# Two-layer transformer kernel: order of the logarithms, double-buffered rounded values, PSUM banks and residual sums in the feed-forward part

## The diff under test

The third group's logarithm moves behind the second load of Ln, its inverse root behind the second load of Exp, and parts of the norm are reordered on PE and DVE. Odd groups get a second pair of buffers for split gu. "Down" of the last group writes bank 4, and the transposes of the third group write bank 1. GpSimd makes the residual sums of groups 0 to 2 ahead of the first split of gu, and that of group 3 behind it. The table load of Sqrt moves behind the last splits, and the statistics of the third group ahead of the last residual addition.

```diff
+        gated_parts = ((gu_hi, gu_lo), (gu_hi2, gu_lo2))
+        def down_bank(j):
+            return 4 if j == GROUPS - 1 else 6
+        def final_bank(j):
+            return 1 if j == GROUPS - 2 else 7
...
                 def gated_low(J):
-                    after(pool, s_y2, J)
+                    after(pool, s_y2, J - 1)
+                    hi, lo = gated_parts[J % 2]
...
                 hn_low(1)
+                if l == DEPTH - 1:
+                    for j in range(GROUPS - 1):
+                        residual_sum(j)
                 for j in range(GROUPS):
-                    if l == DEPTH - 1 and j == GROUPS - 1:
-                        residual_sum(j)
                     gated_low(GROUPS * l + j)
-                    if l == DEPTH - 1 and j < GROUPS - 1:
-                        residual_sum(j)
+                    if l == DEPTH - 1 and j == 0:
+                        residual_sum(GROUPS - 1)
                     if j + 2 < GROUPS:
                         hn_low(j + 2)
...
+                    if l and t == 1:
+                        pe.wait_ge(s_xf, 2 * GROUPS * l)
...
                     if t == TILES + 1:
                         variance(1)
-                        variance(2)
...
                     if t == TILES + 1:
+                        variance(2)
                         centred(3)
...
-                pe.wait_ge(s_ln, len(FFN_NORM_PARTS) * l + 3)
+                pe.wait_ge(s_ln, len(FFN_NORM_PARTS) * l + 1)
...
-                        if j == 0 and c == 2:
+                        if j == 0 and c == 1:
                             pe.wait_ge(s_ln, len(FFN_NORM_PARTS) * (l + 1))
...
                 def down(j, J):
-                    after(pe, s_xf, 2 * J)
+                    if j == GROUPS - 1:
+                        pe.wait_ge(s_gu, 3 * J + 3)
+                    else:
+                        after(pe, s_xf, 2 * J)
...
+                        if l == DEPTH - 1 and j == GROUPS - 1 and c == len(CHUNKS) - 1:
+                            final_transposes(GROUPS - 2)
...
                 def gated_high(J, c):
-                    after(act, s_y2, J)
+                    after(act, s_y2, J - 1)
...
-                for j in range(3):
+                for j in range(2):
                     variance_log(j)
                 nc.scalar.preload_act_table(ACT.Exp)
                 inverse_root(0)
+                inverse_root(1)
                 square_centred(3)
+                hn_high(0)
                 square_centred(4)
-                inverse_root(1)
-                hn_high(0)
-                inverse_root(2)
                 nc.scalar.preload_act_table(ACT.Ln)
+                variance_log(2)
                 variance_log(3)
                 variance_log(4)
                 nc.scalar.preload_act_table(ACT.Exp)
+                inverse_root(2)
                 inverse_root(3)
...
                         gelu(J, 2)
-                        nc.scalar.preload_act_table(ACT.Sqrt)
...
+                    if j == GROUPS - 1:
+                        nc.scalar.preload_act_table(ACT.Sqrt)
...
-                save_centred(3)
-                save_centred(4)
...
                 times_rstd(0)
                 scale_shift(0)
+                save_centred(3)
+                first_low()
+                save_centred(4)
                 times_rstd(1)
-                first_low()
...
                     var_eps(2, slice(0, 8))
+                    final_stats(2)
+                    invert_std(2, slice(0, 8))
+                    final_bias(slice(0, 8))
                 residual2(GROUPS - 1, GROUPS * (l + 1) - 1)
-            invert_std(2, slice(0, 8))
-            final_bias(slice(0, 8))
-            final_stats(2)
             final_stats(3)
```

More of the change, by code:

```diff
@@ L102, in build @@
         big = sb("big", [P, 7 * 1024])
+        big_at = nc.sbuf_base - 4 * 7 * 1024
         pbuf = big[:, 0:2 * N].rearrange("p (u n) -> p u n", u=2)
@@ L126, in build @@
                                       for a, n in enumerate(("hn_hi", "hn_lo", "gu_hi", "gu_lo")))
+        width = len(CHUNKS) * GROUP
+        gu_hi2, gu_lo2 = (nc.alloc_sbuf_tensor_at(f"{n}", [P, width], R, offset=big_at + 4 * (4096 + width * a))
+                          for a, n in enumerate(("gu_hi2", "gu_lo2")))
+        gated_parts = ((gu_hi, gu_lo), (gu_hi2, gu_lo2))
         qt_hi = nc.alloc_sbuf_tensor_at("qt_hi", [P, N], R, offset=arena_at + 4 * N * 3)
@@ L471, in gated_low @@
                         pool.wait_ge(s_ghi, 3 * J + c + 1)
-                        g.tensor_tensor(gu_lo[0:m, part], gu[0:m, part], gu_hi[0:m, part].bitcast(F), ALU.subtract).then_inc(s_glo, 1)
+                        g.tensor_tensor(lo[0:m, part], gu[0:m, part], hi[0:m, part].bitcast(F), ALU.subtract).then_inc(s_glo, 1)
                 def residual_sum(j):
@@ L784, in down @@
                 def down(j, J):
-                    after(pe, s_xf, 2 * J)
+                    if j == GROUPS - 1:
+                        pe.wait_ge(s_gu, 3 * J + 3)
+                    else:
+                        after(pe, s_xf, 2 * J)
+                    hi, lo = gated_parts[J % 2]
                     for c, (o, m) in enumerate(CHUNKS):
                         part = slice(GROUP * c, GROUP * (c + 1))
+                        if l == DEPTH - 1 and j == GROUPS - 1 and c == len(CHUNKS) - 1:
+                            final_transposes(GROUPS - 2)
                         pe.wait_ge(s_glo, 3 * J + c + 1)
-                        ins = one_pass(ps[:, 6, :], (w2_hi[0:m, c, :], w2_lo[0:m, c, :]), (gu_hi[0:m, part], gu_lo[0:m, part]),
+                        ins = one_pass(ps[:, down_bank(j), :], (w2_hi[0:m, c, :], w2_lo[0:m, c, :]), (hi[0:m, part], lo[0:m, part]),
                                        c == 0, c == len(CHUNKS) - 1)
@@ L795, in final_transposes @@
                     pe.wait_ge(s_xf, 2 * (GROUPS * l + j + 1))
-                    after(pe, s_fcopy, j)
+                    if j != 2:
+                        after(pe, s_fcopy, min(j, 2))
                     for t in range(4):
-                        ins = tr(ps[:, 7, P * t:P * (t + 1)], fin[:, GROUP * j + P * t:GROUP * j + P * (t + 1)], ident[:])
+                        ins = tr(ps[:, final_bank(j), P * t:P * (t + 1)], fin[:, GROUP * j + P * t:GROUP * j + P * (t + 1)], ident[:])
                     ins.then_inc(s_ft, 1)
@@ L805, in _ @@
                         down(j - 1, GROUPS * l + j - 1)
-                    if l == DEPTH - 1 and j >= 2:
+                    if l == DEPTH - 1 and 2 <= j < GROUPS:
                         final_transposes(j - 2)
@@ L960, in gated_high @@
                     act.wait_ge(s_gu, 3 * J + c + 1)
-                    after(act, s_y2, J)
-                    act_fn(gu_hi[0:m, part], gu[0:m, part], ACT.Copy).then_inc(s_ghi, 1)
+                    after(act, s_y2, J - 1)
+                    act_fn(gated_parts[J % 2][0][0:m, part], gu[0:m, part], ACT.Copy).then_inc(s_ghi, 1)
                 def final_copy(j):
@@ L1006, in _ @@
                     act_fn(std[:, 0:8], std[:, 0:8], ACT.Sqrt).then_inc(s_sd, 1)
-                    final_copy(2)
             def final_norm(t):
-                act_fn(y_out[:, t, :], y_out[:, t, :], ACT.Identity, bias=std[:, t:t + 1], scale=rstd[:, t:t + 1]).then_inc(s_fa, 1)
+                source = ps[:, final_bank(2), P * (t % 4):P * (t % 4 + 1)] if t >= 8 else y_out[:, t, :]
+                act_fn(y_out[:, t, :], source, ACT.Identity, bias=std[:, t:t + 1], scale=rstd[:, t:t + 1]).then_inc(s_fa, 1)
             act.wait_ge(s_nmr, 1)
@@ L1122, in final_tile @@
             def final_tile(t):
-                return ps[:, 7, P * (t % 4):P * (t % 4 + 1)] if t >= 12 else y_out[:, t, :]
+                return ps[:, final_bank(t // 4), P * (t % 4):P * (t % 4 + 1)] if t >= 8 else y_out[:, t, :]
             def final_stats(j):
-                if j == 3:
+                if j >= 2:
                     dve.wait_ge(s_ft, j + 1)
@@ L1135, in final_stats, with final_bias @@
                     v.bn_aggr(mean_var[:, t, :], stats[:, t, :]).then_inc(s_ba, 1)
+            def final_bias(tiles):
+                v.scalar_tensor_tensor(std[:, tiles], mean_var[:, tiles, 0], -1.0, rstd[:, tiles], ALU.mult, ALU.mult).then_inc(s_nmr, 1)
             def final_norm(t):
@@ L1294, in residual2 @@
                         dve.wait_ge(s_fl, 3)
-                        v.scalar_tensor_tensor(fin[:, part], ps[:, 6, :], cols[:, l, 2:3], fin[:, part],
+                        v.scalar_tensor_tensor(fin[:, part], ps[:, down_bank(j), :], cols[:, l, 2:3], fin[:, part],
                                                ALU.add, ALU.add).then_inc(s_xf, 2)
@@ L1302, in residual2 @@
                         whole = slice(GROUP * j, GROUP * (j + 1))
-                        v.scalar_tensor_tensor(fin[a:b, whole] if l == DEPTH - 1 else xa[a:b, part], ps[a:b, 6, :], cols[a:b, l, 2:3],
```

(9 more changed lines are left out.)

## The computation

```
def _layer(x, wqkv, qs, ksc, wo, lg, lb, w1, b1, w2, b2):
    ...                                # windowed attention
    x = x + o @ wo
    h = shift_token(x)
    mu = h.mean(-1, keepdims=True)
    var = h.var(-1, keepdims=True)
    h = (h - mu) / jnp.sqrt(var + 1e-05) * lg + lb
    h = h @ w1 + b1
    a, g = jnp.split(h, 2, axis=-1)
    h = a * jax.nn.gelu(g, approximate=False)
    x = x + h @ w2 + b2
    return x
for l in range(DEPTH):                 # DEPTH = 2
    x = _layer(...)
...
x = _layernorm(x + _L0_ffn_ref(x, ...), axis=-1)
```

## Where the time went without the edit

| what | value |
|---|---|
| time, median of 3 | 525.23 us |
| profiled execution, its own time | 526.67 us |
| its span | 524.9 us |
| busy share of PE, PEld, DVE, ACT, POOL | 87%, 70%, 67%, 68%, 50% |
| granted TensorE clock, mean | 0.956 |
| ACT table loads in the norm of the second layer | start 473.48, 479.08, 481.23, 483.18 us; 1.28 us each |
| granted clock, 494 to 501 us | 1.00 |
| granted clock, 508 to 516 us | 0.57 |
| end of "down" of the last group to the end of the last norm | 514.9 to 521.6 us |
| VectorE multiplies for the last norm of the last four tiles | start 519.88 us |

### One profiled run, no edit

One profiled execution on the slowest core, in us unless ns is written; L12 is line 12 of the kernel. 1 busy time (PEld: TensorE's weight loads), 2 busy tenths in 40 slices (PEclk: granted clock), 3 DMA queues, 4 the chain that ended last, 5 costly groups with the idle time before them and its releaser, 6 DMA issues.

```text
span 524.9 us, 12235 instructions
## 1 busy us (share of the span) xinstructions
PE 455.8 (87%) x4284; PEld 365.9 (70%) x4284; DVE 349.6 (67%) x1117; ACT 356.9 (68%) x1001; POOL 263.9 (50%) x247
## 2 busy tenths in 40 slices
PE   6877889997997599999987998995799999987973
PEld 3555778886776588888864776774688888855652
DVE  2567544457899777777755464998677777645563
ACT  1433443342897888788886874996888887868664
POOL 6552340001235476666642465881866666550990
PEclk9889999998999999999999797999999999997996
DMA  8433400000232422222265000334122322210002
GB/s 248 142 87 60 83 0 1 1 2 0 81 127 97 148 84 83 81 84 82 82 155 88 0 2 20 121 121 125 39 87 87 83 82 83 84 41 0 0 2 81
DMA packets 42185, 37.71 MB, mean 72 GB/s; under 512 B 21986, under 2 KB 28428, under 8 KB 42124
## 3 DMA queue, kind: packets, MB, share of 16 engines
q1 hardware_dynamic: 42124, 36.92, 24.2%
HBM read 27.47 MB, written 9.44 MB: 70 GB/s over the span
## 4 chain that ended last, share of the span: by engine, by line
PE 38%; DVE 28%; ACT 13%; issue 6%; POOL 4%; DMA 1%; DVEq 0%; POOLq 0%; ACTq 0%
DVE big L1205 7%; PE ps L681 6%; PE ps L713 5%; PE ps L551 4%; PE ps L692 3%; DVE ss L1160 3%; DVE nmax L1045 3%; DVE ot L1217 2%; DVE ss L1154 2%; PE ps L571 2%; PE ps L769 2%; PE ps L564 2%; DVE big L1182 2%; DVE qk_all L1148 2%; PE ps L771 2%
## 5 line engine op out<-in xcount | busy, mean ns | idle before, releaser
L904 ACT ACTIVATE big<-big,smax 128x128 f32<-128x128 f32 x256 | 99.3, 390 | 19.8 <-DVE smax L1205 19.8
L430 POOL TENSOR_TENSOR big<-qk_all,scaled 128x1024 f32<-128x1024 f32 x32 | 77.0, 2406 | 52.7 <-DVE big L1182 34.8
L453 POOL TENSOR_TENSOR big<-big,sinv 128x1024 f32<-128x1024 f32 x32 | 60.7, 1897 | 37.5 <-DVE sinv L1211 37.5
L1205 DVE CUSTOM_DVE_ANT_0 big<-ps,mask,qinv 128x128 f32<-128x128 f32 x240 | 67.6, 347 | 4.0 <-PE ps L681 0.9
L658 PE MATMUL ps<-ident,big 128*128 128x128 f32 x256 | 62.1, 284 | 8.7 <-DVE big L1182 2.5
L904 ACT ACTIVATION_READ_ACCUMULATOR big<-big,smax 128x1 f32 x256 | 48.2, 188 | 0.0
L658 PEld LDWEIGHTS ps<-ident,big 128*128 128x128 f32 x256 | 36.0, 140 | 17.2 <-issue 10.7
L846 ACT ACTIVATE big<-ps,bias 128x129 f32<-128x129 f32 (+15 forms) x16 | 18.7, 1170 | 35.0 <-DVE bias L1048 35.0
L571 PE MATMUL ps<-qk_all,big 128*128 128x128 f32 x272 | 38.0, 285 | 5.1 <-DVE big L231 2.7
L417 POOL CAST hs_hi<-x 128x128 fp32r<-128x128 f32 x16 | 4.6, 290 | 75.1 <-DVE x L1088 55.0
L692 PE MATMUL ps<-ident,big 128*128 128x128 f32 x256 | 38.9, 274 | 3.4 <-POOL big L453 1.8
(11 more groups left out here) (165 smaller groups left out, 1255.1 us busy)
## 6 DMA issues: line engine op xcount, KB each, us to landing
v_dram<-v_tmp SPq DMA_DIRECT2D x32, 256.0 KB, 2.0
vs<-v_dram SPq DMA_DIRECT2D x32, 256.0 KB, 2.8
vm<-v_dram SPq DMA_DIRECT2D x62, 128.0 KB, 3.1
scaled<-in_xpos SPq DMA_DIRECT2D x8, 512.0 KB, 6.6
qk_all<-in_rope SPq DMA_DIRECT2D x4, 512.0 KB, 8.9
wqkv<-in_w_qkv SPq DMA_DIRECT2D x2, 768.0 KB, 4.4
big<-in_x SPq DMA_DIRECT2D x4, 256.0 KB, 8.3
out<-qk_all SPq DMA_DIRECT2D x4, 256.0 KB, 2.3
```

The costliest lines, as they stand in the source:

```text
L430: g.tensor_tensor(tc[u].rearrange("p (s h) d -> p s h d", s=2), qk_all[:, t].rearrange("p (s h) d -> p s h d", s=2), scaled[:, 0, :, t:t + ...
L453: g.tensor_tensor(pr.rearrange("p (b k) -> p b k", b=8), sc[u].rearrange("p (b k) -> p b k", b=8), sinv[:, :, None].to_broadcast([P, 8, P] ...
L904: act_fn(sc[u][:, P * c:P * (c + 1)], sc[u][:, P * c:P * (c + 1)], ACT.Exp, scale=-1.0, bias=smax[:, u, c:c + 1], accum_out=ssum[:, c:c + ...
L1205: v.tensor_tensor_reduce(sc[u][:, P * c:P * (c + 1)], s, (mask2_first if t == 0 else mask2)[:].rearrange("p a k -> p (a k)"), scale=qinv[: ...
```

## Expected

PE was taken as full in most of the first layer until the last split's wait, GpSimd's queue as delaying the second layer's third "up". Sum: 525.2 - 4.0 (first layer) + 0.4 (second) = 521.6 us, range 519.4 to 523.8.

## Timing with the edit

The kernel now needs 1.0% less time.

| | before | after |
|---|---|---|
| time, median | 525.08 us (4 runs, 524.29 to 525.99) | 520.05 us (4 runs, 519.80 to 521.19) |
| profiled execution, its own time | 526.67 us | 520.14 us |
| its span | 524.9 us | 518.3 us |

The ratio is 0.990, with a 95% interval of 0.988 to 0.992: 5.03 us less. The two profiled executions are further apart, 6.6 us of span, since that of before was 1.6 us above its median.

What follows compares the result with a forecast made beforehand.

Steps and rivals of the forecast that it cites:

- First layer, 4.0 us: End of first feed-forward: with two buffers the split follows the last gelu; next projection at 317.3, not 320.93 us, 3.7 us gained.
- The norm's order, 1.1 us in each layer: Norm of both layers: the reordering removes about 1.1 us of ScalarE's idle time, so the following work comes that much earlier.
- The clock in the next projection: Projection after the first feed-forward: "more if the clock stays up" on top of 3.7 us gained, with no size of its own.
- The sums in the second layer: Second feed-forward: moved sums in GpSimd's queue delay the third "up" from 493.69 to 497.3 us; half clock costs 2.6 us.
- limits of -1.2 to +1.0 us: Whole second layer: what it gives, likelier near +1.0; the last "down" ends 1.2 us earlier at full clock.
- 45 matmuls: Second feed-forward: matmuls PE still has up to the third "down", 0.233 us each at full clock, ending by about 509.9 us.
- The statistics ahead of the last residual addition: End of second layer: moved ahead, they delay that addition by about what they save behind it.
- Slower by starved TensorE: GpSimd's queue starves PE twice in second layer (5 us), projection waits cut first layer's gain to 3 us: 527 us; slower 0.06.

## Review

### Why the prediction was right

The gain is 5.03 us (ratio 0.990, 0.988 to 0.992); the forecast was 3.6 us less, with 519.4 to 523.8 us as its range, and 520.05 us was measured. The main cause is the second pair of buffers for split gu: with it taken out and all else kept as in the changed kernel, the kernel took 526.28 us, against 525.76 us for the kernel before. It lost 2.27 us in the first feed-forward and 3.87 us in the second by that. In the first layer the buffers need two helpers to give this, the late table load of Sqrt and an own bank for the last "down", and these two give nothing measurable without the buffers: the first feed-forward of the kernel with one buffer (41.45 us) is that of the kernel before (43.18) less the norm's order (1.18) and the clock (0.56). The norm's new order is a gain of its own. In the second layer the moved residual sums take back what all of them give, so that the net gain lies in the first layer and the attention behind it. About 2.2 of the 5.64 us there are a clock that did not fall in the last "down" (0.56 us in it, 1.65 us in the next projection). The kernel with one buffer kept its clock as well, behind a wait as long as before, so that no run shows the change as the cause of this part.

- *First layer, 4.0 us.* The forecast said that with two buffers the split follows the last gelu, which with the norm's 1.1 us makes 3.7 us (its own times, 320.93 less 317.3, give 3.6), entered as 4.0 in the sum. The time from the norm to the next projection went from 43.18 to 39.18 us. The chain was right for the whole change: from the end of the last "up" to the projection it gave 5.7 us, and 5.45 us were measured (310.48 to 315.93 us). But it gave the credit to the buffers alone, and there it missed. Put into the kernel before by themselves they shortened this stretch by 0.91 us. Two waits had been hidden behind the buffer's: the Sqrt table load, 1.28 us between gelu and rounding, and the emptying of bank 6 by VectorE ahead of the last "down", seen as 1.63 us of idle TensorE. Going on from the buffers, the late load gave 1.46 us, the own bank 0.45 us and the norm's order 1.18 us: 0.91 + 1.46 + 0.45 + 1.18 = 4.00. These are differences of single profiled executions, and a fall of the clock counts in them: in two of the kernels it fell in the last "down" and in three it did not, and a run with the same first-layer code as the changed kernel took 1.61 us longer there through a fall elsewhere. The two waits are sure, as the traces show them; the tenths of the parts are not.
- *The norm's order, 1.1 us in each layer.* Right: 1.18 us and 1.16 us came back when it was undone.
- *The clock in the next projection.* The forecast named this as "more if the clock stays up" and entered at most 0.3 us for it (4.0 for 3.7). It stayed up: nine matmuls took 2.19 us and not 3.84 us, 1.65 us, and the attention stretch ended 1.64 us shorter. This is the term that was mis-sized, and the difference between 3.6 and 5.0 us is no larger than it. It need not last: with the buffers and the late load alone, and with the norm in its old order, the projection was as fast, but the attention was only 0.54 and 0.28 us shorter than before: further on in it the clock fell twice in these two kernels, once in the changed one and not at all in the kernel before.
- *The sums in the second layer.* The mechanism was right: the forecast had GpSimd's low part, sums, split and fourth sum take 13.2 us up to the low part of the third group; they took 12.9 us (477.36 to 490.3). TensorE waited 3.20 us and fell to half clock, for eight matmuls and not thirteen, which cost 1.56 us and not 2.6. (The forecast's limits of -1.2 to +1.0 us do not follow from its terms, as -1.2 and +2.6 make +1.4, and what it called 45 matmuls up to the end of the third "down" are 54.) Counted from the third centring of the norm, the third "up" was 3.29 us late; 2.01 us of it came back by the start of the last "down", whose wait of 3.31 us was gone, and 0.96 us within it, as it ran at full clock where it had run at half.
- *The statistics ahead of the last residual addition.* The forecast said that they delay it by about what they save behind it. They delayed it by 0.88 us (0.98 us behind the last "down", and 0.10 us before) and saved 1.16 us behind it. With this the second feed-forward with the last norm came out as long as before, +0.04 us, where the forecast had +0.4. With the sums in their old places and all else kept the kernel took 516.80 us (ratio 0.9825), and this stretch was 2.88 us shorter, which shows that the sums' new place costs about 3 us. The second buffers are worth 3.87 us in that stretch of the changed kernel, of which 0.86 us lie in the third "up", which ran at half clock for longer without them.
- *Slower by starved TensorE.* The forecast's way to 527 us had GpSimd's queue starve TensorE twice in the second layer and the first layer's gain cut to 3 us. It starved TensorE once (3.20 us), and the first layer kept its gain.

What stays open is why the clock falls behind some waits and not behind others of the same length.

The Trainium skill, page "ScalarE: Activation LUTs", section "What ACT_TABLE_LOAD costs", gives 1283 ns for the load and a further 1380 ns of drain at each switch. The load agrees with the trace (1.28 us); the drain is not seen there, as with the buffers alone the load started when the gelu ahead of it had ended (311.80 + 0.69 us, load at 312.50) and the rounding 1.30 us after the load had (313.80). The measurement decides: moving the load is worth 1.3 us at most, as work of its own.

### What to carry to other kernels

A second buffer pays only if nothing else stands ready behind the wait that it removes: list all that must still happen behind it (here a table load on ScalarE and a bank that VectorE had to empty) and price them in turn, before the buffer gets the credit. Work moved off the end of a queue goes somewhere: three sums of 1.3 us each put ahead of a short step that another engine waits for cost 2.88 us more than in their old places. GpSimd sat idle for 14.4 us just ahead of that step (the idle time in front of its first task in the second feed-forward), so a place there would be the one to try; it wasn't tried.

### What was not expected of the hardware

The clock behind a short wait isn't set by the wait's length alone. Ahead of the last "down" of the first layer TensorE idled 2.28 us in the kernel before and fell to 1.2 GHz 1.2 us later, and idled 2.28 us in the changed kernel with one buffer and did not fall. With the buffers alone it idled 1.63 us and fell, and with the late load as well it idled 1.63 us and did not. By the Trainium skill, page "TensorE: Matmul & The Clock Gate", section "What's actually happening", the chip observes activity on a clock of its own that a kernel's start does not reset; that would fit these four, but no run here shifted a wait in time alone.

In the second layer's attention, some 50 us behind the changed code of the first layer, the granted clock of windows of 8 us was anything from 1.00 to 0.58, in kernels that do the same there, and the whole attention took 145.98 to 151.86 us. This is larger than any single part of the change, so that it took stretches of the trace between two fixed instructions to tell the parts from each other; medians alone did not.
